# Three products of U placed between the transposes of the first layer norm, and weight loads ordered behind the loads of x

### What does this kernel compute?

```python
def layernorm(x): return (x - mean(x)) / sqrt(var(x) + 1e-5)

xn = layernorm(x)                       # x: [8, 2048, 1024]
# feed-forward branch
u = silu(xn @ w1.T * s1) * (xn @ w2.T * s2)            # 1024 -> 4096, "U"
h = gelu(u @ h1.T * hs1)                               # 4096 -> 4096
h = gelu(h @ h2.T * hs2)                               # 4096 -> 4096
ffn = h @ w3.T * s3                                    # 4096 -> 1024
# attention branch on a second layer norm
xn2 = layernorm(xn) * gamma + beta
q, k, v = heads(xn2 @ Wq), heads(xn2 @ Wk), heads(xn2 @ Wv)    # 8 heads of 64
a = sigmoid(heads(xn2 @ Wa + ba)); k = k / max(norm(k), 1e-12)
S_t = a_t * S_{t-1} + outer(k_t, v_t); o_t = q_t @ S_t         # scan over the tokens
attn = o @ Wo + xn
out = x + attn + ffn
```

### Which lines change?

The units of U are put in another order: the first three blocks are taken for the first group of 512 tokens, then for the second, and from the fourth block on as before. Three units, which need only the tiles 0 to 3, are set in TensorE's queue among the transposes of the tiles 4 to 7; their SiLU and their gating stand in the queues of ScalarE and VectorE at the end of steps 5, 6 and 7. The transposes have two pairs of PSUM banks in place of three, so that U's banks are free of them. The slot numbers of the attention branch rise by one. The loads of the second and third block of U's weights wait for x tiles 4 and 5, the projection weights for x tile 7. The wait for the last `xn2` tiles moves to the first projection.

```diff
+U_UNIT = [(i, ti) for ti in range(NTT) for i in range(3)]
+U_UNIT += [(i, ti) for i in range(3, NHC) for ti in range(NTT)]
+U_DONE = [max(k for k, u in enumerate(U_UNIT) if u[0] == i) + 1 for i in range(NHC)]
+EARLY = 3
-A_AT = (2, 4, 22, 24)
+A_AT = (3, 5, 23, 25)
...
-            pT_xn = [ps(f"pT_xn{i}", [128, 1024], BF16, c) for i in range(3)]
-            pT_x2 = [ps(f"pT_x2{i}", [128, 1024], BF16, c) for i in range(3)]
+            pT_xn, pT_x2 = [], []
+            for i in range(2):
+                ps(f"gapd{i}", [128, 512], F32, c)
+                pT_xn.append(ps(f"pT_xn{i}", [128, 1024], BF16, c))
+                ps(f"gape{i}", [128, 512], F32, c)
+                pT_x2.append(ps(f"pT_x2{i}", [128, 1024], BF16, c))
...
                 if i >= 3:
-                    gp.wait_ge(pe_u, k - 4)
+                    gp.wait_ge(pe_u, N_U * h + U_DONE[i - 3])
...
+            gp.wait_ge(x_ld[4], 16)
             load_u(0, 1)
+            gp.wait_ge(x_ld[5], 16)
             load_u(0, 2)
+            gp.wait_ge(x_ld[7], 16)
...
             def ln():                                        # TensorE
-                for tt in range(NT128):
-                    if tt >= 3:
-                        wait_xn_evicted(pe, tt - 3)
-                        wait_xn2_evicted(pe, tt - 3)
+                def turn(tt):
+                    if tt >= 2:
+                        wait_xn_evicted(pe, tt - 2)
+                        wait_xn2_evicted(pe, tt - 2)
                     turn_tile(tt)
+                for tt in range(4):
+                    turn(tt)
+                wait_xn_evicted(pe, 2)
+                wait_xn_evicted(pe, 3)
+                gate_and_value(0, 0)
+                turn(4)
+                gate_and_value(0, 1)
+                turn(5)
+                turn(6)
+                gate_and_value(0, 2)
+                turn(7)
...
             def gate_and_value(h, k):
-                i, ti, K = k // NTT, k % NTT, N_U * h + k
+                (i, ti), K = U_UNIT[k], N_U * h + k
...
             def slots(h):
-                for k in range(SLOTS):
+                for k in range(0 if h else EARLY, SLOTS):
                     gate_and_value(h, k)
...
             def ln():                                        # VectorE
...
                     if tt:
                         back(tt - 1)
+                    if tt >= NT128 - EARLY:
+                        gated(0, tt - NT128 + EARLY)
                 back(NT128 - 1)
...
             def ln():                                        # ScalarE
...
                     if tt + 2 < NT128:
                         ln_front(tt + 2)
                     if tt:
                         back(tt - 1)
+                    if tt >= NT128 - EARLY:
+                        silu(0, tt - NT128 + EARLY)
                 back(NT128 - 1)
```

More of the change, by code:

```diff
@@ L90 @@
 U_ORDER = [i // 2 + NKC * (i % 2) for i in range(NHC)]
-A_AT = (2, 4, 22, 24)
-K_AT = (6, 8, 26, 28)
-Q_AT = (10, 12, 30, 32)
-V_AT = 14
+U_UNIT = [(i, ti) for ti in range(NTT) for i in range(3)]
[3 more added lines that the diff above has]
+A_AT = (3, 5, 23, 25)
+K_AT = (7, 9, 27, 29)
+Q_AT = (11, 13, 31, 33)
+V_AT = 15
 SQ_AFTER, TK_AFTER, QK_AFTER = 3, 8, 3
-SC_AT = 38
-WO_AT = 47
+SC_AT = 39
+WO_AT = 48
 T_AT = (44, 48, 52, 60)
@@ L383, in ln_bank @@
         def ln_bank(g):
-            return g % 3 if g < NT128 else 3
+            return g % 2 if g < NT128 else 2
         def ln_tile_at(h, st, n, step):
@@ L488, in load_u @@
             def load_u(h, i):
-                k = N_U * h + 2 * i
                 if i >= 3:
-                    gp.wait_ge(pe_u, k - 4)
+                    gp.wait_ge(pe_u, N_U * h + U_DONE[i - 3])
                 gp.dma_start(out=w1b[3 * h + i % 3][:, :], in_=w1_d[U_ORDER[i]].rearrange("p c o -> p (c o)")
@@ L553, in gpsimd_program @@
                         name, p = PROJ[j - 2]
-                        if 2 * i - 4 == {"a": A_AT, "k": K_AT, "q": Q_AT}[name][p] + 2:
+                        if 2 * i - 4 <= {"a": A_AT, "k": K_AT, "q": Q_AT}[name][p] + 2 < 2 * i - 2:
                             load_proj(h, j)
-                    if 2 * i - 4 == V_AT + NT128:
+                    if 2 * i - 4 <= V_AT + NT128 < 2 * i - 2:
                         gp.wait_ge(pe_pj, N_G * h + G_INDEX["v", NT128 - 1] + 1)
@@ L613, in bank_g @@
                         pe.wait_ge(ve_out, N_W * h)
+                    else:
+                        for g in (NT128 - 2, NT128 - 1):
+                            wait_xn_evicted(pe, g)
+                            wait_xn2_evicted(pe, g)
                 else:
@@ L786, in tensor_program @@
                     wait_xn_evicted(pe, g)
-                    wait_xn2_evicted(pe, g)
                 if h:
+                    wait_xn2_evicted(pe, NT128 * (h + 1) - 1)
                     pe.wait_ge(ve_out, N_W * h - 4)
@@ L821, in ln_scale, with gated @@
                                  ALU.mult).then_inc(ve_ln, 1)
+            def gated(h, k):
+                oc, ti, K = U_ORDER[U_UNIT[k][0]], U_UNIT[k][1], N_U * h + k
+                if h and oc < NKC and oc % 2 == 0 and ti == 0:
+                    ve.wait_ge(out_st[oc // 2], 16 * 2 * h)
+                ve.wait_ge(ac_u, K + 1)
+                ve.wait_ge(pe_u, K + 1)
+                ve.scalar_tensor_tensor(u_out(oc, ti), pu[2 * (k % 2) + 1][:, :], s2c[:, oc:oc + 1],
+                                        save[k % 2][:, :], ALU.mult, ALU.mult).then_inc(ve_u, 1)
             def ln():
@@ L827, in back @@
                         ve.wait_ge(pe_tx, tt + 1)
-                        ve.tensor_copy(tile_cols(xn, tt), pT_xn[tt % 3][:, :]).then_inc(ve_xe, 1)
+                        ve.tensor_copy(tile_cols(xn, tt), pT_xn[tt % 2][:, :]).then_inc(ve_xe, 1)
                     else:
@@ L832, in back @@
                             op = ve.tensor_scalar(xn2[:, dc * TH + tt * 128: dc * TH + (tt + 1) * 128],
-                                                  pT_x2[tt % 3][:, dc * 128:(dc + 1) * 128],
+                                                  pT_x2[tt % 2][:, dc * 128:(dc + 1) * 128],
                                                   gam[:, dc:dc + 1], bet[:, dc:dc + 1], ALU.mult, ALU.add)
@@ L939, in slots @@
                         sums_ahead(N_P * h)
[L941 to L947, removed]
+                    if h or k >= EARLY:
+                        gated(h, k)
                 ve.wait_ge(ve_u, N_U * (h + 1))
@@ L1106, in xn2_back, with silu @@
                 op.then_inc(ac_x2, 1)
+            def silu(h, k):
+                oc, K = U_ORDER[U_UNIT[k][0]], N_U * h + k
+                if k >= 2:
+                    ac.wait_ge(ve_u, K - 1)
+                elif h and k == 0:
+                    ac.wait_ge(ve_out, N_W * h)
+                ac.wait_ge(pe_gate, K + 1)
+                ac.activation(save[k % 2][:, :], pu[2 * (k % 2)][:, :], AF.Silu,
+                              scale=s1c[:, oc:oc + 1]).then_inc(ac_u, 1)
             def ln():
@@ L1195, in slots @@
                                 pH[n % 2][:, :].rearrange("q (p c) -> q p c", c=CHUNK)).then_inc(ac_o, 1)
[L1197 to L1204, removed]
+                    if h or k >= EARLY:
+                        silu(h, k)
             def layers(h):
```

### Where does the old version spend its time?

The page is one execution under the profiler, slowest core; times in us unless marked ns, Lnnn a source line. Parts: engine busy times, 40 slices in busy tenths (PEclk is TensorE's granted clock), DMA queues, the critical chain, the costliest instruction groups (busy, mean ns, idle before and its releaser), DMA issues.

```text
span 2455.7 us, 31199 instructions; the slowest of 8 cores (2439.9 to 2455.7 us)
## 1 busy us (share of the span) xinstructions
PE 2382.5 (97%) x11472; PEld 1093.9 (45%) x11472; DVE 914.3 (37%) x1237; ACT 655.3 (27%) x1018; POOL 237.8 (10%) x462
## 2 busy tenths in 40 slices
PE   4999989999999999999799999899999999999998
PEld 3444434444444444444344444344444444444443
DVE  5324752322234222326433247432322532222353
ACT  5746212111111111111356551111111111111110
POOL 1111100000000000000011111000000000000000
PEclk9999999999999999999899999999999999999999
DMA  6545765554545455547775558555454545554575
GB/s 130 77 70 83 131 125 93 86 91 81 95 78 95 81 93 85 93 83 147 158 116 74 75 80 158 109 86 88 85 95 78 94 79 93 85 92 84 92 130 128
DMA packets 84963, 239.09 MB, mean 97 GB/s; under 512 B 9424, under 2 KB 9552, under 8 KB 84304
## 3 DMA queue, kind: packets, MB, share of 16 engines
q0 software_dynamic: 63936, 195.06, 49.7%
q1 hardware_dynamic: 20880, 42.03, 7.0%
HBM read 415.32 MB, written 16.78 MB: 176 GB/s over the span
## 4 chain that ended last, share of the span: by engine, by line
PE 89%; DMA 5%; DVE 3%; issue 1%; ACT 1%; DVEq 0%; SPq 0%; ACTq 0%; POOLq 0%
PE pX L725 38%; PE pZ L725 19%; PE pu L604 16%; PE pY L725 9%; PE pG L629 3%; DMA xf_t<-xf 2%; DMA res<-xf_t 1%; DMA ring<-w3t 1%; PE pG L638 1%; DVE region L969 1%; DMA xin<-x 1%; ACT xn L1104 1%; DVE region L965 0%; DVE ring L989 0%; DVE xn L832 0%
## 5 line engine op out<-in xcount | busy, mean ns | idle before, releaser
L725 PE MATMUL pX<-region,ring 128*128 128x512 bf16 x4608 | 1031.2, 379 | 3.1 <-DVE ring L1010 3.1
L725 PEld LDWEIGHTS pX<-region,ring 128*128 128x128 bf16 x4608 | 450.6, 98 | 547.4 <-issue 6.5
L725 PE MATMUL pZ<-region,ring 128*128 128x512 bf16 x2304 | 520.8, 379 | 0.0
L725 PEld LDWEIGHTS pZ<-region,ring 128*128 128x128 bf16 x2304 | 225.4, 98 | 271.4
L1039 DVE SCALAR_TENSOR_TENSOR save<-pX,save 128x512 f32<-128x512 f32 x72 | 49.8, 692 | 575.3 <-PE pX L725 575.3
L604 PE MATMUL pu<-xn,w1b 128*128 128x512 bf16 x1024 | 246.7, 384 | 16.6 <-DVE region L946 13.7
L725 PE MATMUL pY<-region,ring 128*128 128x512 bf16 x1152 | 262.1, 381 | 0.0
L604 PE MATMUL pu<-xn,w2b 128*128 128x512 bf16 x1024 | 242.2, 379 | 0.0
L946 DVE SCALAR_TENSOR_TENSOR region<-pu,cv,save 128x512 bf16<-128x512 f32 x128 | 95.9, 749 | 296.7 <-ACT save L1203 170.9
L1010 DVE TENSOR_TENSOR ring<-ring,ring 128x2048 bf16<-128x2048 bf16 x72 | 88.2, 1224 | 242.8 <-PE pX L725 242.8
L725 PEld LDWEIGHTS pY<-region,ring 128*128 128x128 bf16 x1152 | 113.2, 98 | 136.9 <-issue 2.2
(11 more groups left out here) (110 smaller groups left out, 1465.8 us busy)
## 6 DMA issues: line engine op xcount, KB each, us to landing
ring<-h1t POOLq DMA_DIRECT2D x128, 512.0 KB, 6.4
ring<-h2t POOLq DMA_DIRECT2D x128, 512.0 KB, 6.4
w1b<-w1t POOLq DMA_DIRECT2D x64, 256.0 KB, 4.9
w2b<-w2t POOLq DMA_DIRECT2D x64, 256.0 KB, 6.6
ring<-w3t POOLq DMA_DIRECT2D x32, 512.0 KB, 7.4
xin<-x SPq DMA_DIRECT2D x16, 512.0 KB, 9.2
xf_t<-xf SPq DMA_DIRECT2D x32, 256.0 KB, 9.0
res<-xf_t SPq DMA_DIRECT2D x32, 256.0 KB, 10.3
```

Of the source, the lines that this page charges most:

```text
L725: op = pe.matmul(bank[:, :], w[:, kc * 128:(kc + 1) * 128], region[b][:, kc * 512:(kc + 1) * 512], start=(start and kc == 0), stop=True, s ...
```

### What were the times without the change?

| | before |
|---|---|
| time, median of 3 | 2462.34 us (2461.83 to 2620.9) |
| profiled execution: time, and span of its slowest core | 2457.28 us, 2455.7 us |
| spans of the 8 cores | 2439.9 to 2455.7 us |
| TensorE busy | 2382.5 us (97%) |
| VectorE, ScalarE, GpSimd busy | 37%, 27%, 10% |
| first matmul of U begins | 45.65 us |
| TensorE busy within 5 to 45 us of the span | 14.9 us |
| eight transposes of a tile, for `xn` and for `xn2` | 1.01 us, 1.06 us |
| mean DMA, whole span | 97 GB/s |
| DMA in 10 to 30 us, by stretches of 5 us | 227, 240, 250, 240 GB/s |

### Faster or slower?

The edit hardly moved the run time (-0.28%).

The kernel after takes 2455.12 us (median of 8 runs). Its ratio to the kernel before is 0.9972, with a 95% interval of 0.9959 to 0.9986: about 7 us (0.28% of 2461) less, with 3 to 10 us inside the interval. So the kernel became faster by more than its measurement is uncertain, and by more than three times the 2 us that were forecast.

What follows compares the result with a forecast made beforehand. VectorE and ScalarE set the layer norm's pace; afterwards TensorE is never idle for long. Half a microsecond from early units plus VectorE's 1.6 us of waiting give about 2 us: 2462.3 to 2460.5 us, range 2454 to 2466.

Steps and rivals of the forecast that it cites:

- In-order queues eat nearly all of the 10 us: Layer norm: three units moved into TensorE's idle time would give about 10 us, but queued work slips, leaving half a microsecond.
- Later loads take away 1.6 us of waiting for x: Layer norm: the later weight loads remove VectorE's 1.6 us of waiting for x, which shifts the chain as a whole.
- After the layer norm TensorE is never idle for long: Rest of the program: the change gains only by bringing forward when three units of U are done, 57.5 us before.
- the rest of the program holds the same products: After the layer norm: the products stay the same as before; no time of its own was given.
- The way to slower: Layer norm: all three units run at the first gate product's rate, 6.5 us each, two in the chain; about 2465 us.

### Why was the prediction right in the layer norm and wrong in the sum?

**The main cause.** The kernel became about 6 to 7 us faster, and more than half of that has nothing to do with the layer norm. The diff also moved the attention branch one slot later, so the output projection began one slot later against weight loads and sums of VectorE that keep their slots. With that projection alone moved by one slot, and nothing else changed, the kernel took 3.6 us less (4.1 by the mean of the eight cores); with all of the attention branch's slots raised it took 3.6 us less as well (3.3 by the mean). The whole change took 6.4 us less in the same comparison (5.0 by the mean). The standard error of such a difference is about 1 us for the slowest core and 0.6 for the mean.

**Why that stage waits.** The projection's residual tiles go through eight buffers, and the ninth load follows the first store, so a round trip of two transfers must fit into three or four slots of about 5.2 us. Before, it took 21.9 us in the first half and 20.3 in the second (means), with the weights of U and of the first layer coming in beside it and a DMA share of 1.05. VectorE then stands before the `xf` tile, the gating of U behind it, and TensorE behind the gating: 10.3 us a core over both halves. With the four 512 KB loads of the first layer's weights taken out of that stage in each half the round trip took 17.1 and 15.5 us, the waits fell to 0.2 us and the kernel took 12.4 us less. So these loads make the difference between waiting and not waiting. The shift by one slot works otherwise: the round trip took 21.8 and 19.2 us with the projection alone moved, hardly less than before, and TensorE's waits fell only to 6.7 us. The Trainium skill says, in "DMA: Bandwidth & Descriptors", section "Issuing engines are not separate DMA queues", that transfers begun by different engines run on the same 16 DMA engines and interleave. This case's traces agree: the residual's loads are issued by SyncE and the weights by GpSimd, and the former took 10.6 us in the first half beside all of the latter and 7.9 without the first layer's.

**Point by point.**

- *In-order queues eat nearly all of the 10 us: right.* With the first unit set in front of tile 4, VectorE and ScalarE were to wait for TensorE and their later work to slip. The forecast put VectorE's copy of tile 4 at 40.8 us and the end of its first gating at 47.6; they were at 41.56 and 47.82. It had the slots go on near 57 without the loads' effect, and they did at 57.39 on the slowest core; the means of the cores were 56.6 and 55.5 us in two executions, against 57.5 before.
- *Sizes in it were off and cancelled, so that 57 came out so closely is in part luck.* The first unit took 6.44 us and not 5.1, as both its products ran at the slow rate after 6.29 us of idleness (3.57 and 3.07 us for eight matmuls, against 1.89; the profile gives a granted clock of 1.00 there, so the rate is read from the durations). The third took 5.14 and not 3.8: in the stretch from 50 to 55 us the granted clock was 0.66, a mean of the two levels. Against that, each set of eight transposes from tile 4 on took 0.61 us and not 1.01 to 1.06.
- *Later loads take away 1.6 us of waiting for x: too much.* By the mean of the cores the waits of over 0.3 us came to 1.33 us, and they shrank to 0.95 and 0.36 in two executions of the whole change. The longest wait before, for tile 3, went; what is left is mainly the wait for tile 2, which lands no earlier when the loads are held back (13.8 us against 13.5, with that edit alone).
- *"After the layer norm TensorE is never idle for long" and "the rest of the program holds the same products": this step failed.* The second is true of the work and was used as if it were true of the waits; the first is not true. The diff shifted every slot number of the attention branch by one, and this was priced at nothing. That missing term was 3.6 us; with it the forecast's 2 us would have become 5.6, inside the measured interval of 3 to 10. The rows for it were in the trace of before: a wait of 6.03 us at 327.72 us, and another of 6.51 at 1543.55, both ended by VectorE behind a transfer.
- *The way to slower,* units at the slow rate in the chain (6.5 us each), did happen for the first unit and in part for the third, but not for the second (two times 1.89 us for its products); the faster transposes paid it back.

**What stays open.** By the slowest core's times the layer-norm part is 2.8 us (6.4 less 3.6); by the means of the cores it is 1.8 us (5.02 less 3.26), with a standard error of 0.6, and that agrees with the 0.9 to 2.0 us of the traces. How a shift by one slot helps is not shown. It did not make the residual's loads faster (10.8 and 9.6 us against 10.6 and 10.1); it changed which of them are slow, the last three before and the twelfth to fourteenth with the projection moved. Of the weight loads beside the projection only those of the first layer were moved. Whether the shift acts through them, through the loads of U, which come every second slot, or through VectorE's sums for the first layer, which keep their slots too, was not tried.

### What carries over to other kernels?

When a diff renumbers a schedule, look at each stage that it shifts for work that keeps its place, first of all at transfers, and price the shift by the waits that stand there before the change. A page that shows TensorE busy 97% of the time still hid 10 us of waits with 2.4 us of slow matmuls behind them in one stage of two times some 40 us; removing them was worth about twice the whole change under study. Setting work into another engine's idle time pays only as far as the in-order queues on all engines let the later work pass: here three units of 3.45 us moved forward bought one to three microseconds.

### What did the runs show of the hardware?

A wait costs more than its length when TensorE's clock falls behind it, and how one sum of waits is cut matters. In the stage of the output projection, eight matmuls took 3.57 us after a wait of 6.03 us and 3.50 after 6.51, but 1.89 after each of three waits of 2.69, 1.58 and 1.69 us. The 5 us that hold most of the first of them had a granted clock of 0.50, the lower of the two levels, 1.2 of 2.4 GHz (kernel before, core 1; columns as in the windows above):
```profile
325.00:330.00 5.00, 2.28 (x6) 0.87 (x7) 5.00 (x8) 0.00 (x0) 0.00 (x0) 0.50 0.58 214
```
The Trainium skill, in "TensorE: Matmul & The Clock Gate", section "What's actually happening", describes a clock gate that halves the rate when the engine has been idle. The trace agrees: eight matmuls at half the rate take about twice the 1.89 us, and 3.57 is close to that. The length of a wait alone does not decide it: in the kernel after, a wait of 3.35 us was followed by 1.89 us on one core, and a wait of 2.54 us by 3.36 on another:
```profile
1537.64 3.36 PE L632 MATMUL pu<-xn,w1b 128*128 128x512 bf16 x8 [2.54 <-DVE region L862]
```

The size of the waits differs from core to core and from execution to execution of one kernel (in one execution of before 2.9 to 8.8 us in the first half), although all cores run the same program. That spread goes with the traffic: with the first layer's weights loaded early it was 0 to 1.2 us, and the slowest core was 8.3 us behind the fastest in the mean of its runs, against 13.2 us for the kernel before beside it.
